# Attention and GRU in one kernel: the attention stage's side chains in another order

## The diff under test

The squares and row sums of x's rows, and the scaling by them, go from a batch's first group (two batches ahead) to its last group (three batches ahead); the first use, batch 2, stays in group 0. The affine of x goes from VectorE to ScalarE, and stands there with its rounding (x_high) in the second group (in the third for batch 0). x's transpose goes from the second group to the first. q's first tile is turned on TensorE in the third group, inside the first large piece, where it was in the second group, inside the second piece. q's other tile is turned on VectorE before the reciprocals of the third group. On ScalarE k is rounded first in the third group, and q's scaling and rounding stand behind the maxima's copy. In the last batch, the two output products are computed by chunks of four heads, three of the four chunks inside the last groups. Some squares and normalizations of VectorE change places.

The diff, cut to its core:

```diff
@@ -46,13 +46,18 @@
 def within(G):
 
     b, w = G // 4, G % 4
-    return ("turn", b + 1, 0, 0) if w == 1 and b + 1 < NB else None
+    return ("turn", b + 1, 0, 0) if w == 2 and b + 1 < NB else None
+
+
+def rows(G):
+
+    b, w = G // 4, G % 4
+    return 2 if G == 0 else b + 3 if w == 3 and b >= 0 and b + 3 < NB else None
 
 
 def behind(G):
 
-    b, w = G // 4, G % 4
-    return ("sums", b + 2) if w == 0 and b + 2 < NB else None
+    return ("sums", rows(G)) if rows(G) else None
 
 
 PASS = {5: [], 6: [("project", 0, 1, 0)], 7: [("rows", 1, 0)]}
@@ -60,7 +65,7 @@
     for _k, _x in enumerate(slots(_G)):
         if _x:
             PASS[6 + _k].append(_x)
-    PASS[5] += [_x for _x in (("maxima", _G + 1) if _G + 1 < NP else None, behind(_G), within(_G)) if _x]
+    PASS[5] += [_x for _x in (within(_G), ("maxima", _G + 1) if _G + 1 < NP else None, behind(_G)) if _x]
 for _i in range(2):
     PASS[6 + _i].append(("out", NB - 1, _i))
 BANK = {_x: _k for _k in PASS for _x in PASS[_k]}
@@ -507,8 +512,8 @@
                     pe.wait_ge(s_xlo, 2 * b - 1)
                 terms = [(c, xp, wp) for c in range(KC) for xp, wp in ((xh, wqh), (xl, wqh), (xh, wql))]
                 for k, (c, xp, wp) in enumerate(terms):
-                    if k == 8 and between:
-                        between()
+                    if between:
+                        between(k)
                     last = pe.matmul(pB, xp[e2][:, c, m], wp[:, c, n], start=(k == 0), stop=(k == 3 * KC - 1))
                 last.then_inc(s_qkv, 1)
 
@@ -616,11 +621,24 @@
                     pe.wait_ge(s_wl, KC)
                 for c in range(KC):
                     for k, (op, wp) in enumerate(((oh[(b + 1) % 2], wo_h), (ol[(b + 1) % 2], wo_h), (oh[(b + 1) % 2], wo_l))):
-                        if (c, k) == (2, 2) and between:
-                            between()
+                        if between:
+                            between(3 * c + k)
                         last = pe.matmul(ps[:, bank, :], op[:, c, m], wp[:, c, :], start=(c == 0 and k == 0),
                                          stop=(c == KC - 1 and k == 2))
                 last.then_inc(s_op, 1)
+
+            def out_chunk(i, c):
+
+                bank = BANK["out", NB - 1, i]
+                m = slice(128 * i, 128 * i + 128)
+                if c == 0:
+                    bank_free(("out", NB - 1, i))
+                pe.wait_ge(s_ol, 4 * (NB - 1) + c + 1)
+                for k, (op, wp) in enumerate(((oh[NB % 2], wo_h), (ol[NB % 2], wo_h), (oh[NB % 2], wo_l))):
+                    last = pe.matmul(ps[:, bank, :], op[:, c, m], wp[:, c, :], start=(c == 0 and k == 0),
+                                     stop=(c == KC - 1 and k == 2), skip_group_check=True)
+                if c == KC - 1:
+                    last.then_inc(s_op, 1)
 
             def turn_first_x1(bank):
                 v = bank.rearrange("p (c t) -> p c t", c=KC)
@@ -722,7 +740,8 @@
                 if piece:
                     passed(piece, between)
                 elif between:
-                    between()
+                    between(4)
+                    between(8)
 
             def group(G):
 
@@ -732,18 +751,28 @@
                 if G >= 0:
                     times_v(G)
                     row_sums(G)
-                fill(first, (lambda: turn_maxima(G + 1)) if G + 1 < NP else None)
+
+
+                def turns(k):
+                    if k == 4 and within(G):
+                        passed(within(G))
+                    if k == 8 and G + 1 < NP:
+                        turn_maxima(G + 1)
+
+                if G > 4 * (NB - 1):
+                    for i in range(2):
+                        out_chunk(i, G % 4 - 1)
+                fill(first, turns)
                 if G + 1 < NP:
                     scores(G + 1)
                 if behind(G):
                     passed(behind(G))
-                inner = within(G)
-                fill(second, inner and (lambda: passed(inner)))
+                fill(second, None)
 
             for G in range(-1, NP):
                 group(G)
             for i in range(2):
-                passed(("out", NB - 1, i))
+                out_chunk(i, KC - 1)
             turn_first_x1(ps[:, 5, :])
             for q, c in XG:
                 x_group(0, q, c)
@@ -797,18 +826,9 @@
 
             def turn_x(m):
                 v.wait_ge(s_xs2, m - 1)
+                if m > 2:
+                    v.wait_ge(s_xa, 2 * (m - 2))
                 v.transpose(xt, xq).then_inc(s_xt, 1)
-
-            def affine(b, half):
-                r = xt.rearrange("p (r c t) -> p c r t", r=8, c=KC)
-                v.wait_ge(s_xt, b - 1)
-                if b > 2:
-                    v.wait_ge(s_xlo, 2 * b + half - 4)
-                for k in range(2):
-                    c = 2 * half + k
-                    done = v.tensor_scalar((xf, xf1)[half][:, k, :].rearrange("p (r t) -> p r t", r=8), r[:, c], Aff[:, c, b:b + 1],
-                                           Shf[:, c, b:b + 1], ALU.mult, ALU.add)
-                done.then_inc(s_xa, 1)
 
             def squares(b, i, g):
                 k = nth(b, i, g)
@@ -981,32 +1001,37 @@
                     squares(n, 1, 1)
                     normalize(n, 0, 1)
                 elif w == 1 and n < NB:
+                    normalize(n, 1, 0)
                     squares(n, 0, 0)
-                    normalize(n, 1, 0)
-                elif w == 3 and b and n < NB:
-                    out_sum(b - 1, 1)
+                elif w == 2 and n < NB:
+                    turn_q(n)
+                elif w == 3 and n < NB:
+                    if b:
+                        out_sum(b - 1, 1)
+                    if rows(G):
+                        x_sums(rows(G))
                 recips(G)
                 scale(G)
                 if w == 0 and n < NB:
-                    if m < NB:
-                        x_sums(m)
+                    if G == 0:
+                        x_sums(2)
+                    squares(n, 1, 0)
                     normalize(n, 1, 1)
-                    squares(n, 1, 0)
-                    if m < NB:
-                        x_mean(m)
+                    if G == 0:
+                        x_mean(2)
+                    elif m < NB:
+                        turn_x(m)
                 elif w == 1 and n < NB:
+                    turn_k(n)
+                    if b == 0:
+                        turn_x(m)
                     normalize(n, 0, 0)
-                    turn_k(n)
-                    if m < NB:
-                        turn_x(m)
-                        affine(m, 0)
                 elif w == 2 and n < NB:
-                    if m < NB:
-                        affine(m, 1)
-                    turn_q(n)
                     if b:
                         out_sum(b - 1, 0)
                 elif w == 3 and m < NB:
+                    if rows(G):
+                        x_mean(rows(G))
                     squares(m, 0, 1)
                 elif w == 0:
                     out_sum(b - 1, 0)
@@ -1109,6 +1134,17 @@
                 else:
                     s.wait_ge(s_ssp, m - 2)
                 s.activation(sqx, xq.rearrange("p (r f) -> p r f", r=8), ACT.Square).then_inc(s_xsq, 1)
+
+            def affine(b, half):
+                r = xt.rearrange("p (r c t) -> p c r t", r=8, c=KC)
+                s.wait_ge(s_xt, b - 1)
+                if b > 2:
+                    s.wait_ge(s_xlo, 2 * b + half - 4)
+                for k in range(2):
+                    c = 2 * half + k
+                    done = s.activation((xf, xf1)[half][:, k, :].rearrange("p (r t) -> p r t", r=8), r[:, c], ACT.Identity,
+                                        bias=Shf[:, c, b:b + 1], scale=Aff[:, c, b:b + 1])
+                done.then_inc(s_xa, 1)
 
             def x_high(b, half):
                 h = slice(2 * half, 2 * half + 2)
@@ -1299,21 +1335,21 @@
                 keep(slots(G - 1)[1])
                 if G:
                     high(G - 1)
-                if w == 0 and m < NB:
-                    square_blocks(m)
+                if rows(G):
+                    square_blocks(rows(G))
+                if w == (1 if b else 2) and m < NB:
+                    for half in range(2):
+                        affine(m, half)
+                        x_high(m, half)
                 if w == 2 and n < NB:
+                    round_k(n)
                     keep_turned_q(n, 0)
-                    scale_q(n)
-                    round_q(n)
-                    if m < NB:
-                        x_high(m, 0)
                 if G + 1 < NP:
                     keep_maxima(G + 1)
                 keep(slots(G)[0])
                 if w == 2 and n < NB:
-                    round_k(n)
-                    if m < NB:
-                        x_high(m, 1)
+                    scale_q(n)
+                    round_q(n)
                 if G + 1 < NP:
                     exps(G + 1, 0)
```

(6 more changed lines are left out.)

## The computation

```python
# x: (16, 256, 512), cond: (16, 512); 16 heads of 32
def attention(x, emb, ...):
    scale, shift = split(emb @ W_emb + b_emb)
    xn = rms_norm(x, g_norm) * (1 + scale) + shift     # rms over 512
    q, k, v = split_heads(xn @ W_qkv)
    q, k = rms_norm(q, g_q), rms_norm(k, g_k)          # rms over 32
    o = merge_heads(softmax(q @ k.T * 32 ** -0.5) @ v)
    return o + o @ W_out
x = x + attention(x, cond, ...)
x = x + gru(initial_state=cond, inputs=x, ...)         # 256 steps, one after the other
```

## Baseline

| what | value |
|---|---|
| time, median of 3 | 1824.44 us (1824.43 to 1825.14) |
| profiled execution: its own time, its span | 1822.64 us, 1820.7 us |
| TensorE (PE) busy in the span | 1674.1 us, 92% |
| VectorE (DVE) busy | 1190.8 us, 65% |
| ScalarE (ACT) busy | 799.8 us, 44% |
| GpSimd (POOL) busy | 479.7 us, 26% |
| mean granted TensorE clock | 0.971 |
| chain of work that ended last: PE, POOL, DVE, issue, ACT | 69%, 13%, 9%, 5%, 3% |

### Its profile

The page is one execution under the profiler, slowest core; times in us unless marked ns, Lnnn a source line. Parts: engine busy times, 40 slices in busy tenths (PEclk is TensorE's granted clock), DMA queues, the critical chain, the costliest instruction groups (busy, mean ns, idle before and its releaser), DMA issues.

```text
span 1820.7 us, 69326 instructions
## 1 busy us (share of the span) xinstructions
PE 1674.1 (92%) x29781; PEld 1165.4 (64%) x29781; DVE 1190.8 (65%) x4200; ACT 799.8 (44%) x2211; POOL 479.7 (26%) x531
## 2 busy tenths in 40 slices
PE   8789888888888888879999999999999999999998
PEld 6456555555555555547777777777777777777776
DVE  5666666677666666646666666666666666666665
ACT  4544444444444444424444444444444444444444
POOL 4444444444444444401111111111111111111111
PEclk9889999999999999989999999999999999999999
DMA  5222333333233332371011111111111111111110
GB/s 186 82 55 72 77 77 82 81 78 77 68 76 77 81 81 61 89 177 30 25 31 28 29 29 30 29 27 31 26 32 26 31 27 31 28 28 30 27 29 15
DMA packets 233227, 99.87 MB, mean 55 GB/s; under 512 B 141180, under 2 KB 213704, under 8 KB 232920
## 3 DMA queue, kind: packets, MB, share of 16 engines
q1 hardware_dynamic: 232800, 95.40, 20.8%
q10 hardware_dynamic: 120, 0.04, 0.0%
HBM read 58.38 MB, written 36.96 MB: 52 GB/s over the span
## 4 chain that ended last, share of the span: by engine, by line
PE 69%; POOL 13%; DVE 9%; issue 5%; ACT 3%; DMA 1%; SPq 0%; DVEq 0%; POOLq 0%; ACTq 0%
PE ps L761 36%; PE ps L643 18%; POOL rq L1404 8%; PE ps L512 5%; PE ps L621 3%; DVE nmx L871 2%; PE ps L584 2%; POOL xb L1386 1%; POOL msq L1400 1%; POOL ol L1410 1%; POOL rxp L1383 1%; DVE xf L809 1%; PE ps L601 1%; DVE PS L880 1%; DVE kT L837 1%
## 5 line engine op out<-in xcount | busy, mean ns | idle before, releaser
L643 PE MATMUL ps<-wih,x1T 128*32 128x192 f32 x8192 | 378.4, 327 | 1.2 <-ACT ps L1332 1.2
L761 PE MATMUL ps<-whh,hTE 128*32 128x192 f32 x8192 | 355.0, 326 | 1.1 <-DVE hTE L1060 1.1
L761 PE MATMUL ps<-whh,hTO 128*32 128x192 f32 x8192 | 355.0, 326 | 0.0
L1475 POOL TENSOR_TENSOR outG<-hG,x1g 128x128 f32<-128x128 f32 x255 | 116.7, 458 | 893.3 <-DVE hG L1053 893.3
L1345 ACT ACTIVATE v<-ps 128x128 f32<-128x128 f32 x512 | 140.2, 274 | 412.6 <-PE ps L761 412.6
L643 PEld LDWEIGHTS ps<-wih,x1T 128*32 128x32 f32 x8192 | 246.3, 110 | 89.1 <-ACT ps L1332 1.4
L761 PEld LDWEIGHTS ps<-whh,hTE 128*32 128x32 f32 x8192 | 232.7, 110 | 101.4 <-DVE hTE L1060 21.7
L761 PEld LDWEIGHTS ps<-whh,hTO 128*32 128x32 f32 x8192 | 232.7, 110 | 100.1 <-DVE hTO L1060 20.2
L1033 DVE SCALAR_TENSOR_TENSOR v<-v,ps 128x64 f32<-128x64 f32 x512 | 113.7, 222 | 247.6 <-ACT v L1345 247.6
L1404 POOL TENSOR_TENSOR rq<-msq,mh 128x16 f32<-128x16 f32 x64 | 190.4, 2976 | 5.3
L1353 ACT ACTIVATE v<-v 128x64 f32<-128x64 f32 x512 | 131.6, 257 | 132.7 <-DVE v L1038 132.7
(11 more groups left out here) (144 smaller groups left out, 2036.3 us busy)
## 6 DMA issues: line engine op xcount, KB each, us to landing
xres<-in_x_dram SPq DMA_DIRECT2D x32, 256.0 KB, 2.9
xscr<-x1s SPq DMA_DIRECT2D x32, 256.0 KB, 2.0
xblk<-x1s SPq DMA_DIRECT2D x128, 64.0 KB, 2.6
x1g<-xscr SPq DMA_DIRECT2D x128, 64.0 KB, 2.0
out_dram<-outG SPq DMA_DIRECT2D x252, 32.0 KB, 1.7
x1n<-xblk SPq DMA_DIRECT2D x124, 64.0 KB, 1.9
kscr<-kx SPq DMA_DIRECT2D x30, 256.0 KB, 2.0
kx<-kscr SPq DMA_DIRECT2D x60, 128.0 KB, 2.6
```

The costliest lines, as they stand in the source:

```text
L643: last = pe.matmul(gb[pr % 2][q][32 * j:32 * j + 32, 64:256], x1T[:, tt % 2, r, c, :], wig[:, c, :, 128 * j + 64 * q:128 * j + 64 * q + 64 ...
L761: last = pe.matmul(gb[e][q][32 * j:32 * j + 32, 0:192], h[:, c, :], whg[:, c, :, 128 * j + 64 * q:128 * j + 64 * q + 64], start=False, sto ...
L1475: g_.tensor_tensor(outG[:, tt % 2, k, :], hG[:, t % 2, :], x1g[tt % 2][:, k // 2, :], ALU.add).then_inc(s_og, 1)
```

## Forecast, written ahead of the run

The prediction took TensorE to bound the attention stage only between waits (busy 40.5 of 49 us a batch). Waits removed, new waits, clock and last outputs summed as 95 - 21 + 7 + 3 = 84 us, so 1740 us, 1714 to 1772.

## On the chip

Run time went down by 5.8%.

The kernel after takes 1719.15 us (1718.14 to 1720.35, 4 runs) against 1824.68 us before: a ratio of 0.9422, with a 95% interval of 0.9405 to 0.9438, so 105.5 us less. The forecast was 1740 us, 1714 to 1772. The profiled span went from 1820.7 to 1718.2 us, 102.5 us less.

A forecast was written before the change was run, and what follows sets the result against it.

The forecast's parts named there:

- three waits: TensorE's attention-stage waits for turned maxima, q's normalized rows and P's sums: 108.5 us together, about 95 us to be removed.
- The largest wait: Third group, TensorE's 52.9 us for the turned maxima: with the copy first, ScalarE's 6.73 us stall should nearly go.
- Moving x's scaling off GpSimd's path and q's turn one group later: GpSimd's 1.90 us scaling preceded the power q's normalization awaited 4.24 us; both moves were to cut the 35.5 us wait.
- P's sums in the third group: TensorE's 20.1 us wait for sums of P's tiles; the late normalization held up the DVE work behind it.
- The affine off VectorE: x's affine leaves DVE, one of the moves credited within the about 95 us taken from the three waits.
- The new wait: New waits from the moved affine, scaling and transpose in the attention stage: charged 1.5 us for 14 batches, 21 us.
- The clock term: TensorE's granted clock of 0.93 should rise with fewer stalls, returning about 0.5 us a batch, 7 us.
- The last outputs by chunks: Last batch: taking three quarters of the last two output products into idle groups gives some 3 us.

## Afterwards

### Why the forecast of a large gain was right, and where its sum was not

The change took 105.5 us off (1824.68 to 1719.15 us; 1740 was forecast) because it ended most of three waits that held up TensorE in every batch of the attention stage. They came to 108.5 us (52.9 for ScalarE's copy of the maxima, 35.5 for q's normalized rows, 20.1 for P's sums) and to 35.1 us after (1.8, 2.7 and 30.6), so 73.4 us less. In the profiled executions the span fell by 102.5 us: TensorE's idle time by 80.0 us and its busy time, for the same 29781 matmuls, by 22.5 us. The other 6.6 us of idle time have in the main a source that the forecast left out: TensorE's wait for the row sums of x fell from 7.7 to 0.5 us as they moved to another group, and with them back in the first group it is 7.7 us again.

**The largest wait had its cause in ScalarE's order: right, and shown.** ScalarE stood 6.73 us for q's transpose with the maxima's copy behind it. The kernel before with the copy alone moved ahead took 1762.00 us, 63 of the 105.5 us. In the new kernel the old order alone costs nothing (1720.25 us), because q's transpose also comes earlier there; with the transpose late as well the time is 1759.53 us. The change repairs this wait twice: the copy's place alone brought it from 52.9 to 1.8 us in the old kernel, and without it the early transpose holds it at 11.3 us in the new one.

**Moving x's scaling off GpSimd's path and q's turn one group later: credited as if both helped.** They are two ways round the same late normalization. With the scaling back alone (x's transpose and affine then come one group later) the new kernel took 1708.95 us, 10 us less than with it moved; with the turn back alone 1718.98 us, the same; with both back 1753.57 us, with 25.8 us of waiting for q's rows and 28.5 us for the PSUM bank that the turned tile and the maxima share. So one of the two is needed. As the change places x's transpose, the scaling's move is the worse choice, since it lengthens another chain; with that transpose one place earlier the kernel with the scaling moved took 1695.31 us, and the same with the scaling in its old place was not run. On the kernel before, with the maxima's copy already ahead, the turn's move made things worse by itself (1762.00 to 1784.40 us): the wait went to P's sums behind the same late normalization, 4.12 us in one piece, and half speed followed each of these waits.

**P's sums in the third group: that they stood behind the late normalization was right, what freed them is argued.** In the old kernel two transposes and half of the affine stood between q's last normalization and the sums, 4.2 us from start to start; in the new one the transposes go ahead of the normalization, and it is 0.6 us. No run puts that order back alone.

**The affine off VectorE: near nothing.** With it back on VectorE the kernel took 1721.65 us, 2.5 us more.

**The new wait was foreseen in kind; its size came out by errors that cancel.** The forecast charged 21 us for three new delays: ScalarE's affine ahead of the maxima, the scaling ahead of k's norms, x's transpose ahead of P's sums. The first cost nothing (ScalarE had 0.74 us to spare). The other two appeared as TensorE's wait of 2.1 us in the second group of 13 batches, 27.4 us. The old waits gave back 100.8 us (51.1, 32.8 and 16.9), where 95 was forecast. So 95 - 21 = 74 us against 100.8 - 27.4 = 73.4 us is in part luck. With x's transpose put into the time in which VectorE stands for GpSimd's power the kernel took 1695.31 us and the wait for P's sums went from 30.6 to 16.2 us, which shows that this chain made it.

**The clock term was mis-sized.** The forecast gave 7 us to a higher granted clock; TensorE's busy time fell by 22.5 us, and with the maxima's copy alone by 17.4 us. It is the clock, since busy time times mean granted clock stayed the same (1674.1 x 0.971 = 1626 us, 1651.6 x 0.984 = 1625 us). In the old kernel half speed followed each of eight waits of 3.92 us for the maxima; matmuls then ran 0.43 us apart instead of 0.23, about the ratio of the two levels 1.2 and 2.4 GHz. This term is the 15 us by which the forecast was short, and most of its error of 21 us.

**The last outputs by chunks: 3 us forecast, nothing measured.** Whole they give 1718.60 us. From the last row sums to the GRU's first matmul the chunks bring 17.1 us down to 12.1, but the three groups ahead of the last take 30.4 us instead of 25.7. Each of these groups waits for its own maxima and exponentials, and a chunk ahead of the turned maxima lengthens that chain.

What stays open: the order with q's scaling ahead of the copy had 10.0 us more idle time than the new kernel and 10.5 us less busy time, at a clock of 1.00 against 0.98 from 150 to 650 us. Half speed followed 1 of its 13 waits of 2.1 us, and 6 of 13 in the new kernel. No run tells why.

### What to carry to other kernels

When an engine that works in program order stands for something late, look at what it holds up behind itself: to reorder one engine's list, so that the urgent copy goes ahead of the instruction that waits, was worth 63 of 105.5 us here with no work removed. To move the instruction that waits can just move the wait, as long as something else stands behind the same late producer (22 us lost here); ask which late producer several waits have in common, and fill the time in which an engine stands for it with work whose inputs are ready (24 us for one transpose moved up by a place). Parts of a change can be substitutes, so undo them in pairs as well as singly, and write TensorE's idle and busy time apart, because a wait can also cost the matmuls after it.

### What the runs showed of the hardware

TensorE's clock fell around waits of some 2 to 4 us that came once or twice in a batch of some 45 us: behind all eight waits of 3.92 us in the old kernel and all 13 of 4.1 us in the one with the copy ahead and the turn later, but behind 6 of 13 waits of 2.1 us in the new kernel and 1 of 13 in the one with q's scaling ahead of the copy. Across these runs the busy time of the same 29781 matmuls ranged from 1641.1 to 1674.1 us. It did not follow the idle time closely: 1641.1 us went with 76.6 us of idle time, and 1651.6 us with 66.6 us. GpSimd's power of 128 x 16 numbers takes 2.9 us, four times in a batch, and in the fastest kernels it is what VectorE stands for ahead of P's sums.
